# Products denr and nu of the first subtile's attention front on VectorE in place of GpSimd, with the front's order by that of the later cycles

### Which function is being tuned?

```python
q, k, v = split(x @ w_qkv)                  # per head
q, k = elu(q) + 1, elu(k) + 1
run_kv_f, run_kv_s = decay_scan(k * v, log_a), decay_scan(k * v, log_b)
run_ks_f, run_ks_s = decay_scan(k, log_a), decay_scan(k, log_b)   # out[t] = d*out[t-1] + in[t]
den_f = clip(sum(q * run_ks_f, axis=-1), eps)   # the same for _s
out_f = q * run_kv_f / den_f                    # the same for _s
x = layernorm(x + concat(out_f, out_s) @ w_out)
x = layernorm(x + (silu(x @ wg.T) * (x @ wu.T)) @ wd.T)   # weights int8 values, scaled
```

### What does the change do?

GpSimd's loop over the pairs is taken out; of it only the load of the next subtile's x is left, released when the second qphi is done. VectorE makes denr and nu of all pairs, by the tokens dr and nu that it had for the later subtiles. The three prologue lists are put into the order of the cycle: VectorE takes qphi and dr ahead of kv, and nu and of of a pair ahead of the next pair's kphi; TensorE takes den of a pair ahead of the next pair's q; ScalarE takes rc (the reciprocal of the denominators) ahead of the next pair's ek. The waits on GpSimd's two semaphores become waits on VectorE's.

```diff
--- before.py
+++ after.py
@@ -46,24 +46,26 @@
 
 
 
-PE_PRO = ("k0 q0 v0 k1 q1 den0.0 den0.1 v1 k2 q2 den1.0 den1.1 v2 tx0 tx1 k3 "
-          "q3 tx2 tx3 den2.0 den2.1 v3 den3.0 den3.1 wp0.5")
+PE_PRO = ("k0 q0 v0 k1 den0.0 den0.1 q1 v1 k2 den1.0 den1.1 q2 v2 tx0 tx1 k3 "
+          "den2.0 den2.1 q3 v3 tx2 tx3 den3.0 den3.1 wp0.5")
 PE_CY = ("k0 w0 v0 w1 q0 ty0 ty1 n0.0 den0.0 n0.1 den0.1 ty2 ty3 k1 n1.0 n1.1 v1 q1 "
          "g0 g1 den1.0 g2 den1.1 g3 k2 g4 g5 v2 g6 g7 q2 g8 g9 g10 den2.0 "
          "k3 g11 den2.1 g12 v3 g13 g14 q3 g15 g16 g17 den3.0 g18 den3.1 "
          "g19 g20 g21 g22 g23")
-ACT_PRO = ("cq0 cq1 cq2 ek0 cq3 eq0 cq4 ek1 cq5 rc0.0 rc0.1 eq1 cq6 cq7 ek2 "
-           "cq8 rc1.0 rc1.1 eq2 ex0 ex1 cq9 cq10 ek3 ex2 ex3 cq11 rc2.0 rc2.1 "
-           "eq3 cwp0 "
+ACT_PRO = ("cq0 cq1 cq2 ek0 cq3 eq0 cq4 rc0.0 rc0.1 ek1 cq5 cq6 eq1 cq7 "
+           "rc1.0 rc1.1 ek2 cq8 cq9 eq2 ex0 ex1 cq10 rc2.0 rc2.1 ek3 cq11 eq3 "
+           "ex2 ex3 cwp0 "
            "cwp1 rc3.0 rc3.1 cwp2 cwp3 cwp4 cwp5")
 ACT_CY = ("ek0 cwo6 cwo7 sqa0 eq0 sqa1 ey0 ey1 rc0.0 rc0.1 ey2 ey3 ek1 sqb0 eq1 sqb1 "
           "s0 s1 rc1.0 s2 rc1.1 s3 ek2 s4 s5 s6 s7 eq2 s8 s9 s10 rc2.0 ek3 "
           "s11 rc2.1 s12 s13 s14 eq3 s15 s16 s17 rc3.0 s18 rc3.1 "
           "s19 s20 s21 s22 s23")
-DVE_PRO = ("kphi0 sk0.0 sk0.1 kv0 qphi0 sv0.0 sv0.1 stc0 kphi1 sk1.0 sk1.1 "
-           "of0.0 of0.1 kv1 qphi1 sv1.0 sv1.1 stc1 kphi2 sk2.0 sk2.1 of1.0 "
-           "of1.1 kv2 qphi2 sv2.0 sv2.1 stc2 kphi3 sk3.0 sk3.1 of2.0 of2.1 "
-           "kv3 qphi3 sv3.0 sv3.1 stc3 nu3.0 nu3.1 of3.0 of3.1")
+DVE_PRO = ("kphi0 sk0.0 sk0.1 qphi0 dr0.0 dr0.1 kv0 sv0.0 sv0.1 stc0 nu0.0 "
+           "nu0.1 of0.0 of0.1 kphi1 sk1.0 sk1.1 qphi1 dr1.0 dr1.1 kv1 sv1.0 "
+           "sv1.1 stc1 nu1.0 nu1.1 of1.0 of1.1 kphi2 sk2.0 sk2.1 qphi2 dr2.0 "
+           "dr2.1 kv2 sv2.0 sv2.1 stc2 nu2.0 nu2.1 of2.0 of2.1 kphi3 sk3.0 "
+           "sk3.1 qphi3 dr3.0 dr3.1 kv3 sv3.0 sv3.1 stc3 nu3.0 nu3.1 of3.0 "
+           "of3.1")
 DVE_CY = ("kphi0 sk0.0 sk0.1 z0.0 z0.1 z0.2 z0.3 kv0 sv0.0 sv0.1 z1.0 z1.1 "
           "nma0 z1.2 z1.3 nma1 qphi0 dr0.0 y0 dr0.1 stc0 nu0.0 nu0.1 y1 "
           "of0.0 r0.0 r0.1 r0.2 r0.3 of0.1 kphi1 sk1.0 sk1.1 r1.0 r1.1 nmb0 "
@@ -337,8 +339,6 @@
     p_f = sem("p_f")
 
     g_cast = sem("g_cast")
-    g_dr = sem("g_dr")
-    g_nu = sem("g_nu")
 
     a_cast = sem("a_cast")
     a_ex = sem("a_ex")
@@ -657,22 +657,8 @@
                             in_=work[:, c * DM:(c + 1) * DM]).then_inc(
                                 s_out, 16)
 
-        for pr in range(NPR):
-            if pr == 1:
-                cast_x(1)
-            g.wait_ge(v_q, pr + 1)
-            g.wait_ge(v_scan, 8 * pr + 4)
-            for b in range(2):
-                if pr:
-                    g.wait_ge(p_den, 2 * pr - 1 + b)
-                g.tensor_tensor(two(denr[b].ap()), q_twice(pr, b),
-                                two(ks_runs(b)), OP.mult).then_inc(g_dr, 1)
-            if pr + 1 < NPR:
-                g.wait_ge(v_scan, 8 * (pr + 1))
-                g.wait_ge(v_st, pr + 1)
-                for b in range(2):
-                    g.tensor_tensor(two(kv_runs(b)), q_twice(pr, b),
-                                    two(kv_runs(b)), OP.mult).then_inc(g_nu, 1)
+        g.wait_ge(v_q, 2)
+        cast_x(1)
         for M in range(3):
             cast_gu(M)
         for sg in range(NSG):
@@ -773,10 +759,7 @@
                 wq_ready(idx, 1)
                 qkv_group(sg, 1, A_ps).then_inc(p_q, 1)
             elif kind == "den":
-                if sg == 0:
-                    t.wait_ge(g_dr, 2 * idx + b + 1)
-                else:
-                    t.wait_ge(v_dr, 2 * (idx - NPR) + b + 1)
+                t.wait_ge(v_dr, 2 * idx + b + 1)
                 t.wait_ge(v_kv, n_kv)
                 if n_den:
                     t.wait_ge(a_ln, n_den)
@@ -947,10 +930,8 @@
                 s.wait_ge(p_q, idx + 1)
                 s.wait_ge(v_kphi, idx + 1)
                 s.activation(ebuf[:], A_ps[:], AF.Exp)
-                if 1 < idx < 5:
-                    s.wait_ge(g_nu, 2 * (idx - 1))
-                elif idx >= 5:
-                    s.wait_ge(v_nu, 2 * (idx - 4))
+                if idx > 1:
+                    s.wait_ge(v_nu, 2 * (idx - 1))
                 s.activation(qb[a % 2][:], A_ps[:], AF.Relu).then_inc(a_q, 1)
             elif kind == "rc":
                 s.wait_ge(p_den, n + 1)
@@ -1060,11 +1041,8 @@
                                        OP.min, OP.add).then_inc(v_kphi, 1)
             elif kind == "sk":
                 v.wait_ge(v_kphi, idx + 1)
-                if 0 < idx <= NPR:
-                    v.wait_ge(g_dr, 2 * idx)
-                elif idx:
-                    v.wait_ge(v_dr, 2 * (idx - NPR))
                 if idx:
+                    v.wait_ge(v_dr, 2 * idx)
                     v.wait_ge(v_st, idx)
                 scans(sg, a, b, kphi, ks_runs(b), 1)
             elif kind == "kv":
@@ -1101,10 +1079,7 @@
                 v.tensor_tensor(two(kv_runs(b)), q_twice(a, b),
                                 two(kv_runs(b)), OP.mult).then_inc(v_nu, 1)
             elif kind == "of":
-                if idx < NPR - 1:
-                    v.wait_ge(g_nu, n + 1)
-                else:
-                    v.wait_ge(v_nu, n - 5)
+                v.wait_ge(v_nu, n + 1)
                 v.wait_ge(a_rc, n + 1)
                 v.scalar_tensor_tensor(
                     concat.ap().rearrange("p (d e t) -> p d e t", d=2,
```

### What did one profiled run look like?

One profiled execution on the slowest core, in us unless ns is written; L12 is line 12 of the kernel. 1 busy time (PEld: TensorE's weight loads), 2 busy tenths in 40 slices (PEclk: granted clock), 3 DMA queues, 4 the chain that ended last, 5 costly groups with the idle time before them and its releaser, 6 DMA issues.

```text
span 1734.5 us, 23927 instructions; the slowest of 8 cores (1717.3 to 1734.5 us)
## 1 busy us (share of the span) xinstructions
PE 1634.3 (94%) x7394; PEld 729.7 (42%) x7394; DVE 976.3 (56%) x1156; ACT 726.0 (42%) x822; POOL 299.4 (17%) x242
## 2 busy tenths in 40 slices
PE   5568799899999999999999999999999999999998
PEld 2223344344444444444444444444444444444443
DVE  3984766356864767455773556644764557622212
ACT  3651644323561364522653345512654235611412
POOL 0643144243421521112100101000100000000000
PEclk9977788999999999999999999999999999999999
DMA  8789599978997989779776748556656555354841
GB/s 266 212 238 318 160 243 286 278 210 252 248 257 216 291 239 279 210 223 270 198 214 198 198 161 227 169 157 178 182 176 183 164 155 190 121 153 128 270 143 49
DMA packets 171694, 360.27 MB, mean 208 GB/s; under 512 B 68147, under 2 KB 68148, under 8 KB 171572
## 3 DMA queue, kind: packets, MB, share of 16 engines
q1 hardware_dynamic: 163508, 336.72, 65.1%
q0 software_dynamic: 8064, 22.02, 5.7%
HBM read 306.25 MB, written 46.14 MB: 203 GB/s over the span
## 4 chain that ended last, share of the span: by engine, by line
PE 82%; DMA 5%; ACT 5%; issue 2%; DVE 2%; SPq 2%; POOL 1%; ACTq 0%; DVEq 0%; POOLq 0%
PE C_ps L736 17%; PE D_ps L736 16%; PE A_ps L704 12%; PE C_ps L848 7%; PE D_ps L848 7%; PE B_ps L704 6%; PE C_ps L824 6%; PE D_ps L824 6%; ACT junk L973 1%; PE B_ps L784 1%; DMA ring<-wd_s 1%; DVE runs L1045 1%; DMA pst<-wu 1%; ACT L1010 1%; DMA wo_s<-ring 1%
## 5 line engine op out<-in xcount | busy, mean ns | idle before, releaser
L736 PE MATMUL C_ps<-y1T,wg_buf 128*128 128x512 bf16 x1536 | 370.2, 385 | 9.4 <-ACT sgb L1010 9.4
L736 PE MATMUL D_ps<-y1T,wu_buf 128*128 128x512 bf16 x1536 | 368.4, 383 | 0.0
L1153 DVE TENSOR_TENSOR hbuf<-D_ps,sgb 128x512 bf16<-128x512 f32 x192 | 130.6, 683 | 199.8 <-PE D_ps L736 109.5
L1010 ACT ACTIVATE sgb<-C_ps,cv_sb 128x512 bf16<-128x512 f32 x192 | 129.3, 687 | 256.2 <-PE C_ps L736 237.7
L736 PEld LDWEIGHTS C_ps<-y1T,wg_buf 128*128 128x128 bf16 x1536 | 150.9, 99 | 199.1 <-issue 36.0
L736 PEld LDWEIGHTS D_ps<-y1T,wu_buf 128*128 128x128 bf16 x1536 | 151.6, 99 | 185.7 <-issue 18.3
L973 ACT ACTIVATE junk<-work,stat 128x1024 bf16<-128x1024 f32 x60 | 68.8, 1147 | 364.6 <-DVE stat L1138 232.7
L704 PE MATMUL A_ps<-xT,wq_buf 128*128 128x512 bf16 x896 | 208.6, 387 | 0.0
L848 PE MATMUL C_ps<-ring,hbuf 128*128 128x512 bf16 x624 | 185.5, 379 | 3.7 <-DMA ring<-wd_s 3.7
L848 PE MATMUL D_ps<-ring,hbuf 128*128 128x512 bf16 x624 | 185.5, 379 | 0.0
L824 PE MATMUL C_ps<-ring,concat 128*128 128x512 bf16 x480 | 148.9, 393 | 12.3 <-DVE work L1124 6.5
(11 more groups left out here) (138 smaller groups left out, 1554.3 us busy)
## 6 DMA issues: line engine op xcount, KB each, us to landing
wq_buf<-wq_s SPq DMA_DIRECT2D x84, 512.0 KB, 5.7
wg_buf<-wg_s SPq DMA_DIRECT2D x84, 512.0 KB, 4.9
pst<-wu SPq DMA_DIRECT2D x72, 512.0 KB, 8.6
pst<-wd SPq DMA_DIRECT2D x72, 512.0 KB, 6.3
wu_buf<-wu_s SPq DMA_DIRECT2D x60, 512.0 KB, 5.0
ring<-wo_s SPq DMA_DIRECT2D x112, 256.0 KB, 2.8
ring<-wd_s SPq DMA_DIRECT2D x96, 256.0 KB, 2.7
out<-work POOLq DMA_DIRECT2D x28, 512.0 KB, 9.4
```

What stands on the lines that cost most here:

```text
L736: m = t.matmul(ps[:, U % 2 * 512:U % 2 * 512 + 512], wbuf[:, woff + ki * 128:woff + (ki + 1) * 128], y1T[:, ki * ST:(ki + 1) * ST], start= ...
L1010: s.activation(sgb[U % 4][:], C_ps[:, U % 2 * 512:U % 2 * 512 + 512], AF.Silu, scale=cvap("inv127")).then_inc(a_sil, 1)
L1153: v.tensor_tensor(hbuf[:, a * ST:(a + 1) * ST], D_ps[:, U % 2 * 512:U % 2 * 512 + 512], sgb[U % 4][:], OP.mult).then_inc(v_h, 1)
```

### What were the times without the change?

| what | value |
|---|---|
| median of 3 executions | 1735.42 us (1733.84 to 1991.08) |
| profiled execution, its own time | 1736.03 us |
| its span, slowest of 8 cores (core 5) | 1734.5 us (cores 1717.3 to 1734.5) |
| PE (TensorE matmul) busy | 1634.3 us, 94% |
| DVE (VectorE) busy | 976.3 us, 56% |
| ACT (ScalarE) busy | 726.0 us, 42% |
| POOL (GpSimd) busy | 299.4 us, 17% |
| share of the chain that ended last | PE 82%, DMA 5%, ACT 5%, issue 2%, DVE 2% |

### What did the forecast say?

VectorE was taken to bound the first 127 us: 12 us gained less 3 of waits, 9 us passed on to the end by TensorE's pace, 1735.4 less 9 giving about 1726 us, range 1719 to 1735.

### Did it help?

About level: a run takes 0.35% less time than it did.

In the series that ran both kernels on the same chip, the changed kernel takes 1730.24 us (median of 14 executions) and the kernel before 1738.05 us (14). The ratio of the two is 0.9965, with a 95% interval of 0.9951 to 0.9978: the change takes off 6.1 us of 1735.4, with 3.8 to 8.5 us as its interval. The ratios leave out the executions in which one half of the chip ran at a lower clock and took longer; the medians hold them. The profiled execution took 1729.47 us; its slowest core spans 1727.9 us (core 6; the eight cores 1714.1 to 1727.9).

A forecast was written before the change was run, and what follows sets the result against it.

The forecast's parts named there:

- the front: The first 127 us, in subtile 0, where the change acts and VectorE bounds the kernel; forecast to end about 9 us earlier.
- The sum for the front: VectorE in the first 127 us: 12 us gained, 3 us taken off for added waits, so about 9 us earlier.
- 12 from the engines' work: VectorE, first four pairs: pair 0 loses 0.5 us, pairs 1 and 2 gain about 3.4 each, pair 3 about 5.8.
- 3 of waits: VectorE under the new order: qphi0 waits for ScalarE and dependent operations stand closer; 3 us taken off.
- The step that failed: After the last denr: denominators, first output projection, weight cast and store were to pass on the front's 9 us.
- a store of 14.80 us: Behind the output projection's weight cast, where DMA engines are full; forecast to move forward, perhaps not by the whole 9 us.
- The rival way to a slower kernel: VectorE stalls about 5 us in each of four pairs, 20 against 12 gained: about 1743 us.

### Why was the prediction right, and where its path was wrong?

**The main cause.** The kernel is 6.1 us faster (3.8 to 8.5) because VectorE makes the products in less time than GpSimd's making them cost it. On the slowest cores the 32 scans of the front took 64.8 us in sum beside GpSimd and 36.6 us without it, 28.2 us less; the products that moved, seven times two, added 16.5 us (7 of 2.36). With GpSimd made to multiply unused constants beside the changed kernel, VectorE's work slowed again (two products from 2.36 to 6.68 us, four scans from 4.57 to 8.18) and the kernel took 1.0091 of the time before instead of 0.9965.

The Trainium skill, "SBUF — State Buffer", section "SBUF: two separate sides", says that VectorE and GpSimd share a port pair that is locked for a whole instruction, also against a VectorE operation with two SBUF inputs, if the GpSimd operation reads SBUF, so that the other one blocks. The runs come close to it: four scans need 4.57 us by themselves and two GpSimd products 4.66 at their shortest, 9.23 us one after the other, and four scans beside two products took 8.77, or 8.18 where GpSimd had begun first. The port itself shows in no run here.

**The sum for the front was right.** Forecast was that it would end about 9 us earlier, 12 from the engines' work less 3 of waits. Measured are 11.7 us from the engines' work (28.2 less 16.5), and in the mean of the eight cores VectorE ended the front 10.1 us earlier (127.4 to 117.3), so the waits took 1.6.

**The order was priced only as a loss, and that was incomplete.** The forecast took 3 us off for waits of the new order. In fact the gain needs it: with the products on VectorE and the old order kept, the kernel took 1.0024 of the time before (0.9991 to 1.0057), since VectorE, on the slowest core, waited 3.56, 4.26 and 4.09 us in the last pair for k, denominators and v that the old order issues late. With the new order and the products left on GpSimd it took 1.0006 (0.9990 to 1.0022). Only both together gain.

**The step that failed: that the end of the front lies on the path.** The forecast followed the chain from the last product over the denominators, the first output projection and a cast to a store of 14.80 us, and let the whole 9 us through as the likeliest case. What sets the next cycle's start is the sixth cast of the output projection's weights, which waits for its load (10.3 us before the change and 14.8 after, on the slowest cores), ahead of the next exp in ScalarE's queue. That load's time follows the first cast, which frees the buffers and so starts the transfers queued ahead of it: 33.2 us from the first to the sixth cast before the change and 33.0 after, in the means of the cores. And the first cast came only 1.8 us earlier, 8.3 less than the end of the front. About 4 us of these are two copies of the next subtile's transposed x, ex2 and ex3, which the old order made earlier and the new one puts right ahead of that cast: with the two first casts put ahead of these copies, the first cast came 4.0 us earlier than after the change, the next cycle's kphi 4.0 us earlier, and the kernel took 0.9945 of the time before (0.9918 to 0.9973), with the end of the front unchanged. The other 4 or so were gained too late to move the cast: it stands behind the exp and relu of the last pair's q, and from it to the end of the front it is 19.5 us before the change and 15.0 with the casts put ahead, in the means of the cores; VectorE's last four scans of k*v in it took 8.77 and 4.57. With four loads of 512 KB taken from ahead of the awaited load, the 33.0 us became 25.3.

**The size, and the luck in it.** Forecast were 1726 us, 9 us less than before; measured are 1730.24 us and 6.1 us less. The profiles show 2.0 us of it at the next cycle's kphi and 3.1 us at the first gate matmul (the first of the layer behind the attention), in the means of the cores. The rest is not placed: in six variants of the two kernels a shift at the first gate matmul reached the end to about 2 us, by which 3.1 us would make 1 to 5. The slowest cores of the two profiled executions end 6.6 us apart, but from 180 to 260 and from 260 to 300 us the slowest core before ran at a granted clock of 0.77 and 0.87 of full speed, as did one neighbour, that after at 0.89 and 1.00, as did the other six before (0.89 to 0.95 and 1.00); no run here shows that the change causes this. So about 3 us are traced and up to 3 more only measured. That the time fell near the forecast is in part luck: the path by which the 9 us were to reach the end passed on 2 to 3 of them, and the range, 1719 to 1735, began next to the time before, 1735.4.

**The rival way to a slower kernel did not happen.** As a way to a slower kernel the forecast named stalls of VectorE of 5 us in each pair by the new order, 1743 us. On the slowest core after, the waits inside the third and fourth pair were 1.96, 0.93, 0.60 and 1.90 us.

### What carries over to other kernels?

An engine that helps by working beside another is paid for by the other: set the busy engine's time beside the helper against its time alone (here some 4 us lost for every two products, against 2.36 us to make them itself) before any work is split. Moving work and reordering the queues can each be worth nothing alone and something together. And before a gain in a busy engine is passed on to the end, look for what the next stage's first instruction stands behind in its own in-order queue: here a cast, its load, and the transfers that an earlier cast set free.

### What did the runs show of the hardware?

The operations of VectorE with two inputs in SBUF that began while GpSimd multiplied were slowed, not only the scans: two products went from 2.36 to 6.68 us, two outputs from 2.35 to 4.50. One that had begun 0.2 us ahead of a GpSimd product kept its time (kphi, 1.23 us, in the kernel before). GpSimd gave way less: two of its products took 4.66 us where VectorE waited for the first of them, 6.23 beside scans, 4.69 where it had begun before the scans, and 6.69 at most.

The change was not worth the same on all cores. In its profiled execution one core of each pair of neighbours (0, 2, 5 and 7) reached its first gate matmul at 191.2 to 192.5 us and the other at 197.1 to 201.0, and spans of neighbours differed by 7.6 us in the mean of 13 executions, where the kernel before has 6.5 (26 executions). Three of the four later ones had waited for x, 2.10, 3.15 and 4.66 us; the fourth had not. With x loaded earlier no core waited, but the spans still differed by 6.3 us (9 executions), so that wait doesn't explain them. That neighbours compete for memory fits this but was not tested by itself. The Trainium skill, "HBM Reference", section "Specifications (TRN2)", says that the two cores of a domain share its bandwidth; no run here had one of them idle.
